# Lone-node stores ten node steps behind their load, and spread rows copied out a step later, in the edge pass of a graph layer

**Profiler page.** One profiled execution on the slowest core, in us unless ns is written; L12 is line 12 of the kernel. 1 busy time (PEld: TensorE's weight loads), 2 busy tenths in 40 slices (PEclk: granted clock), 3 DMA queues, 4 the chain that ended last, 5 costly groups with the idle time before them and its releaser, 6 DMA issues. The chain is left out here.

```text
span 5022.3 us, 89312 instructions
## 1 busy us (share of the span) xinstructions
PE 3703.1 (74%) x18970; PEld 2722.4 (54%) x18970; DVE 3313.0 (66%) x13964; ACT 2634.2 (52%) x7429; POOL 3237.4 (64%) x2636
## 2 busy tenths in 40 slices
PE   5777748848999966468820059999995899884997
PEld 4666636637777754246610047777774566652443
DVE  5777777745555566446664359899896455658875
ACT  4776746745766654312200028888886566661222
POOL 6888815764333337766637758888884777751655
PEclk9998879978888887689965579999998888886998
DMA  5666624535555555422201132333321455541332
GB/s 139 184 184 183 180 87 130 148 84 156 158 160 150 148 159 160 117 68 70 69 15 31 31 84 83 87 86 86 86 78 55 126 153 150 147 136 41 97 87 66
DMA packets 400316, 559.84 MB, mean 111 GB/s; under 512 B 167560, under 2 KB 184155, under 8 KB 399866
## 3 DMA queue, kind: packets, MB, share of 16 engines
q1 hardware_dynamic: 236702, 439.21, 29.8%
q0 software_dynamic: 161040, 115.30, 10.1%
q10 hardware_dynamic: 2124, 0.98, 0.1%
HBM read 285.65 MB, written 283.18 MB: 113 GB/s over the span
## 5 line engine op out<-in xcount | busy, mean ns | idle before, releaser
L713 POOL DMA_INDIRECT e_xs<-x_after,e_ixs x600 | 729.4, 1216 | 620.7 <-DVE e_ixs L492 420.9
L502 POOL DMA_INDIRECT x_after<-m_u_o,m_pcols x400 | 478.4, 1196 | 337.0 <-issue 330.3
L502 POOL DMA_INDIRECT out_x<-m_u_o,m_pcols x200 | 239.7, 1198 | 274.1 <-issue 180.4
L1871 PE MATMUL n_ps_v<-n_w,n_hid 128*125 128x128 f32 x3200 | 377.5, 277 | 13.8 <-DVE n_v L1970 9.9
L1871 PEld LDWEIGHTS n_ps_v<-n_w,n_hid 128*125 128x125 f32 x3200 | 358.5, 188 | 31.0 <-DVE n_v L1970 11.3
L1897 ACT ACTIVATE n_hid<-n_ps_f,n_b 128x500 f32<-128x500 f32 x400 | 271.0, 678 | 176.6 <-PE n_ps_f L1864 173.7
L1864 PE MATMUL n_ps_f<-n_hT,n_w 128*128 128x500 f32 x800 | 352.4, 583 | 0.0
L807 ACT COPY e_xsT<-e_ps_s 128x500 f32<-128x500 f32 x200 | 113.1, 566 | 409.3 <-PE e_ps_s L742 380.1
L2117 ACT ACTIVATE e_lone_o<-e_lone_o,e_lone_lnnb,e_lone_lnrs 125x128 f32<-125x128 f32 x800 | 326.4, 480 | 0.0
L502 POOL DMA_INDIRECT agg<-m_ro,m_pcols x200 | 241.3, 1206 | 125.8 <-DVE m_pcols L492 65.8
L713 POOL DMA_INDIRECT e_xs<-in_x,e_ixs x200 | 249.7, 1248 | 65.8 <-issue 58.9
(11 more groups left out here) (414 smaller groups left out, 11804.6 us busy)
## 6 DMA issues: line engine op xcount, KB each, us to landing
e_lone_x<-x_after SPq DMA_DIRECT2D x200, 224.0 KB
xd_rows<-e_xd SPq DMA_DIRECT2D x150, 224.0 KB
m_x<-xd_rows SPq DMA_DIRECT2D x150, 224.0 KB
e_lone_x<-in_x SPq DMA_DIRECT2D x100, 224.0 KB
agg<-e_zero SPq DMA_DIRECT2D x50, 448.0 KB
x_after<-e_lone_x SPq DMA_DIRECT2D x100, 224.0 KB
sums<-m_ro SPq DMA_DIRECT2D x100, 224.0 KB
y_rows<-m_u_o SPq DMA_DIRECT2D x100, 224.0 KB
```

Of the source, the lines that this page charges most:

```text
L502: self.nc.gpsimd.indirect_dma_start(dst, bass.IndirectOffsetOnAxis(cols[:, slot, k:k + 1], 0), ro[:, slot, k, :], None, bounds_check=N_NOD ...
L713: nc.gpsimd.indirect_dma_start(rows[:, slot, k, :], None, x_in, bass.IndirectOffsetOnAxis(ix[:, slot, k:k + 1], 0)).then_inc(got[slot], 16)
L1871: i = nc.tensor.matmul(ps_v[0:P, k, :], hid[:, st.slot(2), f, k, :], w2[:, f, :], start=(f == 0), stop=(f == F - 1), skip_group_check=True)
```

**Old kernel.**

| what | value |
| --- | --- |
| time, median of 3 runs | 5033.05 us (5024.27 to 5036.46) |
| profiled execution | 5024.14 us, span 5022.3 us |
| busy over the span: PE, DVE, ACT, POOL | 74%, 66%, 52%, 64% |
| edge pass of layer 1 | about 1137 to 1810 us of the span |
| in it, 1500 to 1600 us: PE, DVE, ACT, POOL busy | 90.64, 55.07, 64.84, 34.00 us |
| same stretch: granted TensorE clock, DMA share, rate | 0.86, 0.51, 145 GB/s |

**Reference program.**

```python
row, col = (edge_index[0], edge_index[1])
Bx = x @ WB + bB
Cx = x @ WC + bC
Ax = x @ WA + bA
m = Bx[row] + Cx[col] + (edge_attr @ WE + bE)
m = jax.nn.sigmoid(m) * Ax[row]
agg = jax.ops.segment_sum(m, col, num_segments=x.shape[0])
return jax.nn.relu(agg + (x @ Wres + bres))
```

**Patch.** In layer 1's edge pass the store of a lone block is issued ten node steps behind its load instead of six, the ring of lone output blocks has ten slots instead of five, and the copy of spread rows to `xd_rows` is issued three steps behind the load of the step instead of two.

```diff
-                        beside = [(2, [(0, lambda st: lone.load(sp, st)), (6, lambda st: lone.store(sp, st))])]
-                        keep_xd = (2, lambda st: spool(sp, st))
+                        beside = [(2, [(0, lambda st: lone.load(sp, st)), (10, lambda st: lone.store(sp, st))])]
+                        keep_xd = (3, lambda st: spool(sp, st))
...
 class LoneNodes1(LoneNodes):
 
 
+    ON = 10
+
     def __init__(self, b, ctx, pre):
         LoneNodes.__init__(self, b, ctx, pre, 1)
         self.x_read = self.held
```

**Estimate beforehand.** TensorE's own work was to become the bound: 52 us of waits almost whole plus half of 49 us of clock, about 75 us saved as loop-end and table-load waits stay, giving 4958 us, range 4905 to 5005.

**After the run.** New time over old: 0.9904, so faster.

The kernel takes 4981.11 us after the change (median of 4 runs, 4976.93 to 4984.57), against 5028.66 us before on the same chip: ratio 0.9904, 95% interval 0.9886 to 0.9922, or 47.6 us less. The profiled execution took 4981.1 us, with a span of 4979.3 us.

A forecast was written before the change was run, and what follows sets the result against it.

The forecast's parts named there:

- The forecast of the y wait: Layer 1's edge pass: VectorE's wait for y rows, 110.0 us in 560 us, 2.6 us a step, should all but vanish.
- TensorE's wait for the lone sum: First term, layer 1's edge pass: 43.8 us in 42 steps, 52 us over the pass, counted as saved almost whole.
- The clock term: Second term, layer 1's edge pass: twelve transposes a step, 81 ns each, 49 us over the pass; half counted.
- The rival: Edge pass: y wait is slack behind TensorE's 91%, becomes VectorE waiting for products; 5040 us; chance of slower 0.04.
- stores and loads bunch together: Part of the same 5040 us case in layer 1's edge pass: stores and loads would bunch; no size of its own.

**Why the prediction was right, and which term was too large.**

**The main cause.** The kernel became 47.6 us faster because the load of y rows no longer stood in the sync engine's queue behind a store that waited for ScalarE. VectorE's wait for y rows fell from 126.8 to 7.6 us over the pass. With the y load alone issued a step earlier, and the store left blocked (252.6 us of waits), the kernel took 4971.07 us, 0.989 of the time before: the gain of the change without the change. With the later store and its ten slots, but the copy of spread rows at its old place, it took 4976.6 us (0.9907); with the ten slots and the later copy, but the store at its old place, 5028.84 us (1.0005). So the store's lag is the part that counts, and the later copy does nothing that can be measured. By the program the lag needs the slots, since a block now stays in its slot longer; no run had the later store with five slots.

**The forecast of the y wait held.** It said that the wait would all but vanish, because what is left in the queue (the lone sum of five blocks back) lets the load go almost a VectorE step earlier. In the step read from the timeline after the change the load was issued 11.6 us before the spread that uses it, against 3.75 us in the step read before it. The sync engine waits 239.7 us for that sum over the pass, and the spread still finds its rows there.

**The term that was too large: TensorE's wait for the lone sum.** The prediction took that wait, 43.8 us in 560 us or 52 us over the pass, as a consequence of late y rows and counted it almost whole. TensorE's matmul waits in the pass were 52.0 us (48.4 for the sum and 3.6 for ScalarE) and became 26.1, so the term was worth 25.9 us. The other half stayed with the y rows on time; it is a handover: the lone product has one PSUM bank, and a product waits until VectorE has taken the one before. With a second bank on top of the change that wait was gone and the kernel took 4921.59 us, 0.979 of the time before. The row gave a waiter and a releaser; it did not say how much of the releaser's lateness came from the y rows.

**The clock term was right in kind, and near in size partly by luck.** For TensorE's clock the prediction counted half of 49 us: twelve transposes a step, each 81 ns longer than those after the products. Over the pass the same 3600 matmuls kept TensorE busy 612.03 us before and 585.79 us after, 26.2 us less, while the granted clock went from 0.88 to 0.91; the other 25.1 us of the 51.3 are idle time. So some 26 us stand against 24.5 counted. But the working does not lead there. The 81 ns is a difference of mean durations, and these matmuls overlap: by the busy times of the two groups in 560 us before the change (34.9 us for 166 transposes after the wait, 49.7 us for 336 after the products) it is 62 ns, and twelve a step make some 37 us over the pass. Taking half was a judgement. And by the groups' busy times the twelve transposes gave only 12.8 us (122.2 to 109.4); nearly as much, 12.2 us (260.4 to 248.2), came from the bias and product matmuls of the lone blocks, which the term left out. The ends of matmuls are modelled in the profile, and neighbouring groups overlap a little, so these shares are estimates as well. The Trainium skill, "TensorE: Matmul & The Clock Gate", in its section on PSUM-queue depth-cycling, tells of a kernel whose TensorE idled briefly between groups of matmuls and so swung between its two clock levels. The runs here agree: in the steady part the granted clock was 0.92 with the short waits, and 0.97 once the second bank had removed them.

**The rival, that VectorE would wait for products instead, came true in part.** The wait that it named, for the lone products, did not grow: 83.6 us over the pass before, 82.4 after. But VectorE's wait for the sigmoid, which follows the edge products, grew by 57.5 us, from 33.2 to 90.7. Against 119.2 us less y wait the pass is 51.3 us shorter. The rival erred in that TensorE's 91% busy share was not a full engine: it held matmuls at a low clock, and waits beside them.

**What to carry to other kernels.**

In a queue that issues in order, look at what stands behind each wait: a store that nobody needs soon can hold back a load that the next step needs. Let the store lag until its data has long been ready, with slots for the lag, or issue the load ahead of it; both gave nearly the same gain here (0.9907 and 0.989). Before counting a wait as gone, ask whether its releaser is late only for the reason that you remove: a handover over one buffer remains, and a second buffer (0.9904 to 0.979 here, on top of the change) may be worth more than the change itself. And do not add up durations of matmuls that overlap: use the busy time of a group for what it costs.

**What the runs showed of the hardware.**

A wait of under half a microsecond can stand ahead of a much longer loss. In the kernel after the change TensorE waited 0.45 us for the lone sum in two steps running. After the first wait the eight product matmuls took 1.14 us, after the second 2.07 us:

```profile
1503.32 1.09 PE L2163 MATMUL e_lone_ps_y<-e_lone_bias,ones 1*125 1x512 f32 x2 [0.45 <-DVE e_lone_o L2381]
...
1504.34 1.14 PE L2165 MATMUL e_lone_ps_y<-e_lone_w,e_lone_xT 128*125 128x128 f32 x8
...
1514.52 1.17 PE L2163 MATMUL e_lone_ps_y<-e_lone_bias,ones 1*125 1x512 f32 x2 [0.45 <-DVE e_lone_o L2381]
...
1515.62 2.07 PE L2165 MATMUL e_lone_ps_y<-e_lone_w,e_lone_xT 128*125 128x128 f32 x8
```

From the bias matmul to the last group of edge transposes TensorE took 2.84 us in the first step (1503.32 to 1506.16) and 4.47 us in the second (1514.52 to 1518.99), 1.6 us more. The granted clock by stretch (stretch, length, busy us of PE, PEld, DVE, ACT, POOL with counts, granted clock, DMA share, GB/s):

```profile
1500.00:1507.50 7.50, 7.05 (x47) 5.11 (x45) 5.56 (x23) 7.11 (x16) 2.42 (x2) 1.00 0.53 150
1515.60:1518.40 2.80, 2.80 (x14) 2.78 (x14) 0.96 (x6) 2.06 (x6) 0.00 (x0) 0.50 0.60 196
1519.30:1523.00 3.70, 3.70 (x29) 3.50 (x28) 2.60 (x14) 2.24 (x3) 1.42 (x2) 1.00 0.64 169
```

That is 2.4 GHz, then 1.2 GHz, then 2.4 GHz again, with TensorE shown busy throughout the low stretch. Equal waits were followed by different clocks; why the clock fell after one and not after the other was not tried. With a second bank for the lone product these waits went and the pass became 55.4 us shorter, 26.5 us of it idle time of TensorE and 28.9 us busy time of the same matmuls, at a granted clock of 0.95 instead of 0.91.

The rival's fear that stores and loads bunch together found no support: with the second bank the pass moved 187 GB/s in its steady part, against 155 before the change, and VectorE's wait for y rows was 8.4 us over the pass.
